# Layer 0 attention regrouped by four heads with transposed scores, and GpSimd's work scheduled anew

## The diff under test

Layer 0 attention works in 16 units, each for the four query heads that share a key head. A unit has 20 steps; a step takes one block of 128 keys for up to 256 queries of all four heads. The scores are made transposed, with the keys on the partitions, so the exponential's result feeds the value product with no transpose. The row maximum is still needed: a first score product in 38 pieces (chunks) with queries on the partitions is made for the next unit, between the steps of the running one, and VectorE reduces it. The negated maxima are split into three bfloat16 parts, transposed, copied, spread by DMA, and added into the transposed scores by a product with ones. A column of ones beside the values gives the sums. There are four key and query buffers and four buffers for the exponentials. GpSimd issues the loads of the next gate or up tile before it computes the present one, decodes three down chunks instead of five before layer 1 attention, and joins the barriers from number 6 on; before its threshold work it waits for barrier 5 of the others alone.

```diff
-DOWN_EARLY = 5
-POOL_JOINS = 4
+DOWN_EARLY = 3
+UNITS = 2 * KV
+STEPS = [(p, c) for p in range(NB // 2) for c in range(2 * p + 2)]
+NSTEP = len(STEPS)
+LAST_STEP = [max(s for s, (q, _) in enumerate(STEPS) if q == p) for p in range(NB // 2)]
...
+CHUNKS = max_chunks()
+NCHUNK = len(CHUNKS[0]) + len(CHUNKS[1])
+FIRST_AT, LAST_AT = 2, 17
...
+RING = 4
+GROUP_BUFFERS = 4
+POOL_JOINS = 6
...
+            def load(m, c, u):
+                q_d, am_d = ((gate_q, gate_am), (up_q, up_am))[m]
+                k, cols = u % 2, slice(u * DQ, (u + 1) * DQ)
+                pool.dma_start(b["q", k][:, :], q_d[bass.ts(c, P), cols]).then_inc(sem(f"dq_moved{k}"), 16)
+                for h in range(2):
+                    pool.dma_start(b["am", k][64 * h:64 * h + 64, :],
+                                   am_d[bass.ds(c * 2 + h, 1), cols].to_broadcast([64, DQ])).then_inc(sem(f"dq_moved{k}"), 16)
+            def tile(m, c, u, following):
+                if following:
+                    load(*following)
+                pool.wait_ge(sem(f"dq_moved{k}"), n * 64 + 48)
...
+            load(0, 0, 0)
+            for m in range(2):
+                with pool.Fori(0, KC - 1) as c:
                     for u in range(4):
-                        k, n = u % 2, (c + m * KC) * 2 + u // 2
-                        cols = slice(u * DQ, (u + 1) * DQ)
-                        pool.dma_start(b["q", k][:, :], q_d[bass.ts(c, P), cols]).then_inc(sem(f"dq_moved{k}"), 16)
-                        for h in range(2):
-                            pool.dma_start(b["am", k][64 * h:64 * h + 64, :],
-                                           am_d[bass.ds(c * 2 + h, 1), cols].to_broadcast([64, DQ])
-                                           ).then_inc(sem(f"dq_moved{k}"), 16)
-                        pool.wait_ge(sem(f"dq_moved{k}"), n * 64 + 48)
-                        nc.gpsimd.tensor_tensor(b["token"][:, :], b["token"][:, :], b["token"][:, :], ALU.mult)
-                        dequantise(pool, nc.gpsimd, b["q", k][:, :], b["am", k][:, :], b["res", k][:, :],
-                                   b["sign"][:, :], b["mag"][:, :], b["acc"][:, :])
-                        pool.dma_start(w_d[m][bass.ds(c, 1), :, cols].rearrange("a p n -> (a p) n"),
-                                       b["res", k][:, :]).then_inc(sem(f"dq_moved{k}"), 16)
+                        tile(m, c, u, (m, c, u + 1) if u < 3 else (m, c + 1, 0))
+                for u in range(4):
+                    tile(m, KC - 1, u, (m, KC - 1, u + 1) if u < 3 else (1, 0, 0) if m == 0 else None)
...
+        def over_units(eng, unit):
+            with eng.Fori(0, UNITS // GROUP_BUFFERS - 1) as t:
+                for k in range(GROUP_BUFFERS):
+                    unit(t * GROUP_BUFFERS + k, k, True)
+            for k in range(GROUP_BUFFERS):
+                unit(UNITS - GROUP_BUFFERS + k, k, k + 1 < GROUP_BUFFERS)
...
+            def load(u):
+                k, seq, g = u % GROUP_BUFFERS, u // KV, u % KV
+                if u >= GROUP_BUFFERS:
+                    eng.wait_ge(sem("st_done_0"), CREDIT + (u - GROUP_BUFFERS + 1) * NSTEP)
+                    eng.wait_ge(sem("max_done_0"), CREDIT + (u - GROUP_BUFFERS + 1) * NCHUNK)
...
+            def spread_max(u, half):
+                k = u % 2
+                eng.wait_ge(sem("max_turned_0"), CREDIT + 2 * u + half + 1)
+                for h in range(4):
+                    at = 32 * (h // 2)
+                    eng.dma_start(b["NM", k][at:at + 3, h % 2, half * 512:half * 512 + 512],
+                                  b["turned", half][3 * h:3 * h + 3, :]).then_inc(sem(f"nm_in{half}{k}_0"), 16)
...
+            def chunk(n, k, u):
+                j, lo, wide, heads = (CHUNKS[0] + CHUNKS[1])[n]
+                if n == 0:
+                    pe.wait_ge(sem(f"qk_in{k}_0"), (u - k + GROUP_BUFFERS) * (256 // GROUP_BUFFERS))
+                pe.wait_ge(sem("max_done_0"), CREDIT + u * NCHUNK + (n - 1))
+                diagonal = lo + wide == P * (j + 1)
+                for i, h in enumerate(heads):
+                    at = i * wide
+                    mm = nc.tensor.matmul(max_bank(n)[:, at:at + wide], b["Q", k][:, h, j * P:(j + 1) * P],
+                                          b["K", k][:, lo:lo + wide], start=True, stop=not diagonal)
+                    if diagonal:
+                        mm = nc.tensor.matmul(max_bank(n)[:, at + wide - P:at + wide], identb[:, :], causalb[:, :],
+                                              start=False, stop=True)
+                mm.then_inc(sem("s_done_0"), 1)
+            def turn_max(half, u, outs):
+                pe.wait_ge(sem("parts_ready_g"), CREDIT + 2 * u + half + 1)
+                pe.wait_ge(sem("o_normal_0"), CREDIT + outs)
+                pe.wait_ge(sem("max_turned_0"), CREDIT + 2 * u + half)
+                for j in range(4):
+                    mm = nc.tensor.matmul(banks[0:12, 7, j * P:(j + 1) * P], b["parts", half][:, j, :, :].rearrange("p h a -> p (h a)"),
+                                          identb[:, :], start=True, stop=True)
+                mm.then_inc(sem("max_in_psum_0"), 1)
+            def scores(s, k, u):
+                p, c = STEPS[s]
+                q0, wide = columns(s)
+                if s == 0:
+                    pe.wait_ge(sem(f"qk_in{k}_0"), (u - k + GROUP_BUFFERS) * (256 // GROUP_BUFFERS))
+                    pe.wait_ge(sem(f"nm_in0{k % 2}_0"), (u - k % 2 + 2) * 32)
+                if p == 2 and c == 0:
+                    pe.wait_ge(sem(f"nm_in1{k % 2}_0"), (u - k % 2 + 2) * 32)
+                pe.wait_ge(sem("p_ready_0"), CREDIT + u * NSTEP + (s - 1))
+                out = [score_banks(s)[:, a, :].rearrange("p (h q) -> p h q", h=2)[:, :, 0:wide] for a in range(2)]
+                for a in range(2):
+                    nc.tensor.matmul(out[a], b["ones"][32 * a:32 * a + 3, :], b["NM", k % 2][32 * a:32 * a + 3, :, q0:q0 + wide],
+                                     start=True, stop=False)
+                for a in range(2):
+                    mm = nc.tensor.matmul(out[a], b["K", k][:, c * P:(c + 1) * P], b["Q", k][:, 2 * a:2 * a + 2, q0:q0 + wide],
+                                          start=False, stop=(c < 2 * p))
+                if c >= 2 * p:
+                    for a in range(2):
+                        mm = nc.tensor.matmul(out[a][:, :, 0:P], causalb[:, :],
+                                              identb[:, :].rearrange("p (o q) -> p o q", o=1).to_broadcast([P, 2, P]),
+                                              start=False, stop=True)
+                mm.then_inc(sem("st_done_0"), 1)
+            def values(s, k, u):
+                p, c = STEPS[s]
+                q0, wide = columns(s)
+                if s == 0:
+                    pe.wait_ge(sem(f"v_in{k % 2}_0"), (u - k % 2 + 2) * 8)
+                if c == 0:
+                    pe.wait_ge(sem("ot_copied_0"), CREDIT + u * 4 + p)
+                pe.wait_ge(sem("p_ready_0"), CREDIT + u * NSTEP + (s + 1))
+                for h in range(4):
+                    mm = nc.tensor.matmul(OT_BANK[32 * h:32 * h + 32, 2 * P - wide:2 * P], b["V", k % 2][:, c, :],
+                                          b["PT", slot(s)][:, h, 0:wide], start=(c == 0), stop=(c == 2 * p + 1))
+                mm.then_inc(sem("av_done_0"), 1)
+            def rows(p, u, turned):
+                pe.wait_ge(sem("ot_copied_0"), CREDIT + u * 4 + (p + 1))
+                pe.wait_ge(sem("o_normal_0"), CREDIT + u * 4 + p)
+                pe.wait_ge(sem("max_turned_0"), CREDIT + turned)
+                for a in range(2):
+                    mm = nc.tensor.transpose(TURN_BANK[:, a * P:(a + 1) * P], b["OT", p % 2][:, a * P:(a + 1) * P], identf[:, :])
+                mm.then_inc(sem("rows_done_0"), 1)
+            def step(s, k, u, ahead, chunks):
+                for at in chunks[:1]:
+                    chunk(*at)
...
+            def exp(s, k, u):
+                q0, wide = columns(s)
+                act.wait_ge(sem("st_done_0"), CREDIT + u * NSTEP + (s + 1))
+                act.wait_ge(sem("av_done_0"), CREDIT + u * NSTEP + (s + 1 - RING))
+                nc.scalar.activation(b["PT", slot(s)][:, :, 0:wide],
+                                     score_banks(s).rearrange("p a (h q) -> p (a h) q", h=2)[:, :, 0:wide],
+                                     ACT.Exp).then_inc(sem("p_ready_0"), 1)
...
+            def largest(n, u):
+                j, lo, wide, heads = (CHUNKS[0] + CHUNKS[1])[n]
+                v.wait_ge(sem("s_done_0"), CREDIT + u * NCHUNK + (n + 1))
+                first, last = heads[0], heads[-1] + 1
+                dst = b["more"][:, first:last, j - 4:j - 3] if lo else b["max"][:, first:last, j:j + 1]
+                src = max_bank(n)[:, 0:wide * len(heads)].rearrange("p (h n) -> p h n", n=wide)
+                dve.tensor_reduce(dst, src, AX.X, ALU.max).then_inc(sem("max_done_0"), 1)
+            def split(half, u):
```

(268 more changed lines are left out.)

20 lines of the change are left out of this document (14 added, 6 removed).

## What the kernel has to compute

```python
# layer 0 attention (xn is the layer-normed input)
scores = jnp.einsum('bhsd,bhtd->bhst', xq, keys) * scale
scores = jnp.where(causal, scores, -jnp.inf)
probs = jax.nn.softmax(scores, axis=-1)
out = jnp.einsum('bhst,bhtd->bhsd', probs, values)
...
# layer 1 feed-forward weights
w = NF4_CODE[q.reshape(-1)]
w = w.reshape(-1, BLOCK) * absmax[:, None]      # BLOCK = 64
...
# layer 1 attention keeps the top 128 scores of a row
_, draft_indices = jax.lax.top_k(draft, num_remain)
```

## Where the time went without the edit

| What | us |
|---|---|
| median of 3 runs (6047.1 to 6060.88) | 6048.96 |
| profiled execution, its span | 6031.2 |
| busy PE, DVE, ACT, POOL | 3091.4, 3437.0, 2992.8, 3725.6 |
| layer 0 attention, its stretch | about 240 to 1375 |
| layer 0 output | about 1375 to 1449 |
| layer 1 projection | 1449 to 1656 |
| layer 1 attention | 1656 to about 5345 |
| GpSimd's 32 gate and up tiles end at | 1317.4 |
| GpSimd idle for their loads, 16 gate and 16 up tiles | 54.3 and 52.2 |
| GpSimd in the first down chunk | 1317.4 to 1376.5 |
| GpSimd in chunks 2 to 4 | 1449.4 to 1646.0 |
| GpSimd's first threshold work of layer 1 | 1671.1 |

### Its profile

One profiled execution on the slowest core, in us unless ns is written; L12 is line 12 of the kernel. 1 busy time (PEld: TensorE's weight loads), 2 busy tenths in 40 slices (PEclk: granted clock), 3 DMA queues, 4 the chain that ended last, 5 costly groups with the idle time before them and its releaser, 6 DMA issues.

```text
span 6031.2 us, 100564 instructions
## 1 busy us (share of the span) xinstructions
PE 3091.4 (51%) x22800; PEld 1807.0 (30%) x22800; DVE 3437.0 (57%) x8676; ACT 2992.8 (50%) x7070; POOL 3725.6 (62%) x10291
## 2 busy tenths in 40 slices
PE   6878888887612322232232233233242322369998
PEld 3455555554301211121121112122121211234443
DVE  5556666663555667567566656767667676630001
ACT  0145555551156655666665566666676666610000
POOL 7777777776667777777777777665656666400000
PEclk8889999998855655566566556566565666689999
DMA  2221212113300000000000000000000000020002
GB/s 73 66 56 45 51 41 50 48 39 74 87 17 10 10 19 10 10 16 13 10 10 19 10 10 17 8 8 14 8 14 7 8 14 7 3 89 7 7 0 63
DMA packets 352318, 161.05 MB, mean 27 GB/s; under 512 B 289200, under 2 KB 309936, under 8 KB 351824
## 3 DMA queue, kind: packets, MB, share of 16 engines
q1 hardware_dynamic: 273616, 115.32, 8.0%
q0 software_dynamic: 11648, 33.05, 1.8%
q10 hardware_dynamic: 66560, 8.39, 0.9%
HBM read 111.04 MB, written 45.61 MB: 26 GB/s over the span
## 4 chain that ended last, share of the span: by engine, by line
POOLq 25%; POOL 17%; issue 17%; PE 13%; DVE 2%; DMA 1%; DVEq 0%; ACT 0%; SPq 0%; ACTq 0%
PE banks L1234 6%; POOLq L793 5%; POOLq L395 4%; PE banks L1242 3%; POOLq L391 3%; POOL p L765 2%; POOL p L768 2%; PE banks L1170 1%; POOLq L856 1%; POOLq L808 1%; POOL lo L775 1%; PE banks L231 1%; POOL p L784 1%; POOLq L803 1%; POOLq L795 1%
## 5 line engine op out<-in xcount | busy, mean ns | idle before, releaser
L671 ACT ACTIVATE junk<-S,nt 128x256 bf16<-128x256 f32 (+6 forms) x1568 | 1280.5, 818 | 1027.6 <-POOLq L808 906.4
L550 PE MATMUL banks<-identf,P 128*128 128x128 f32 x4608 | 820.0, 312 | 1731.1 <-DVE P L1073 1675.2
L550 PEld LDWEIGHTS banks<-identf,P 128*128 128x128 f32 x4608 | 583.8, 161 | 1882.1 <-issue 1585.4
L942 DVE TENSOR_SCALAR_CACHE_REDUCE S<-banks 128x128 f32<-128x128 f32 (+7 forms) x512 | 382.5, 753 | 572.5 <-PE banks L537 571.1
L535 PE MATMUL banks<-K,Q 128*128 128x512 bf16 (+3 forms) x1536 | 498.0, 385 | 360.4 <-DMA K<-qkT 294.1
L620 ACT ACTIVATE PT<-banks 128x512 f32<-128x512 f32 (+3 forms) x1024 | 460.2, 478 | 317.4 <-PE banks L550 311.1
L567 PE MATMUL banks<-PT,V 128*32 128x128 f32 x9216 | 602.5, 300 | 25.1 <-ACT PT L620 24.9
L1073 DVE SCALAR_TENSOR_TENSOR P<-S,theta,E 128x128 f32<-128x128 f32 (+7 forms) x512 | 439.7, 862 | 189.5 <-issue 88.4
L563 PE MATMUL banks<-PT,zeroV 128*32 128x128 f32 x1536 | 211.5, 368 | 590.8 <-ACT PT L620 522.3
L638 ACT ACTIVATE P<-banks,nmax 128x128 f32<-128x128 f32 (+7 forms) x512 | 377.1, 737 | 274.7 <-DVE nmax L913 220.3
L913 DVE TENSOR_REDUCE nmax<-banks 128x1 f32<-128x128 f32 (+7 forms) x512 | 386.4, 755 | 173.1 <-PE banks L537 126.8
(11 more groups left out here) (230 smaller groups left out, 7695.4 us busy)
## 6 DMA issues: line engine op xcount, KB each, us to landing
Q<-qkT SPq DMA_DIRECT2D x512, 64.0 KB, 2.1
K<-qkT SPq DMA_DIRECT2D x512, 32.0 KB, 1.9
qkT<-parts SPq DMA_DIRECT2D x96, 160.0 KB, 2.4
attended<-O ACTq DMA_DIRECT2D x64, 128.0 KB, 2.5
o<-attended SPq DMA_DIRECT2D x32, 256.0 KB, 3.4
gate_up_weights<-dq_res POOLq DMA_DIRECT2D x32, 224.0 KB, 2.3
w_gu<-gate_up_weights SPq DMA_DIRECT2D x14, 512.0 KB, 9.0
xin<-in_x SPq DMA_DIRECT2D x16, 256.0 KB, 2.8
```

What stands on the lines that cost most here:

```text
L550: mm = nc.tensor.transpose(pt_ps(m)[:, c, :], b["P", n % 2][:, at:at + P], identf[:, :])
L671: nc.scalar.activation(b["junk", (n + k) % 2][:, 0:cols], b["S", k][:, r, x:x + cols], func, accum_out=b[result, k][:, r, j:j + 1], **more ...
L942: dve.tensor_scalar(b["S", k][:, r, x:x + width(j)], s_ps(n)[:, 0:width(j)], 1.0, None, ALU.mult, ALU.max, accum_out=b["max", k][:, r, j:j ...
```

## Expected

GpSimd was taken to set the start of layer 1 attention: first threshold work 266 us sooner, 43 us given back in the waves, 6049 - 266 + 43 = 5826 us; predicted 5830 us, 8 in 10 between 5790 and 5900.

## Timing with the edit

The kernel now needs 2.4% less time.

The changed kernel takes 5905.27 us (median of 4 runs, 5885.68 to 5908.9) against 6048.03 us for the kernel before on the same chip. The ratio is 0.9755, with a 95% interval of 0.9736 to 0.9775, so 2.45% faster. The ratio is not that of the two medians, which lie 143 us apart (0.9764); the two profiled executions (6031.2 and 5900.2 us) differ by 131 us. The measured median lies 5 us above the upper end of the predicted 5790 to 5900 us.

What follows compares the result with a forecast made beforehand.

Steps and rivals of the forecast that it cites:

- Two strands meet at the start of layer 1 attention, and GpSimd's will be the later one: Start of layer 1 attention: engines arrive at about 1220 to 1370 us, GpSimd's third early chunk ends at about 1397.
- Layer 0 attention in 700 to 850 us: Layer 0 attention: 16 units, TensorE at 40 to 50 us each, plus the fill and stalls around the turned maxima.
- Loading ahead saves the 106.5 us for which GpSimd idled before its tiles: GpSimd's gate and up tiles: idle 54.3 and 52.2 us saved, so they end near 1211 us instead of 1317.4.
- Two down chunks moved into the waves cost 43 us: Layer 1 attention: a pair of waves takes 235 us with decoding, 213 without; two more such pairs cost about 43 us.
- Three early chunks at 59 to 65 us each: GpSimd after its gate and up tiles: three down chunks at 59 to 65 us each, to about 1397 us.
- The strongest way to the other side, an attention bound by its chains at over 1150 us: Layer 0 attention: dependent steps take over 1150 us, engines arrive as late as before, total 6095 us; slower by over 0.3%: 0.03.

## Looking back

### Why the prediction was right, and where a term was off

The forecast was 5830 us, 8 in 10 between 5790 and 5900, by way of GpSimd setting the start of layer 1 attention. The kernel took 5905.27 us where it took 6048.03 before. The mechanism and the way of the change were right; the time is at the upper edge of the range, 5 us above it, since one term of the sum failed.

The words used below: GpSimd decodes the gate and up weights in 32 tiles, then the down weights in chunks, some of them early (before layer 1 attention) and the others during its waves; its first threshold work marks the start of what layer 1 attention waits for. A DRAIN is the instruction by which its code lets a step begin only after the one before it is done.

The main cause of the 2.45%: GpSimd is free for layer 1 attention 155 us sooner (third down chunk done at 1491.3 us, where the fifth was done at 1646.0), and the other engines, by the shorter layer 0 attention, arrive soon enough to use it. Most of the 155 us come from decoding two chunks fewer. Some 9 us come from the barrier at which GpSimd had stood between the second and the third chunk, and only 9 us from the tiles, which ended at 1308.0 instead of 1317.4 us. The first threshold work moved from 1671.1 to 1496.0 us, 175 us: 20 us more than the 155, mostly since GpSimd had stood 15 us for ScalarE's first scores before and no longer does. The new attention with GpSimd's work left as it was took 6040.34 us, ratio 0.9996; GpSimd's changes with the old attention took 6058.87 us, ratio 1.0029. Each part alone is worth nothing or less, and both together take 143 us off the median.

- **Two strands meet at the start of layer 1 attention, and GpSimd's will be the later one.** Right. ScalarE stood idle 90 us until GpSimd's first threshold was ready, and with one early chunk instead of three the start came 109 us sooner and the kernel took 5844.88 us.
- **Layer 0 attention in 700 to 850 us.** A little over the upper end: 857 us, from 1135. TensorE was busy 759 us of it, 47 us for each of the 16 units, inside the 40 to 50 us that were estimated, and the other 98 us are waits and idle time. It cost nothing, since the other engines reached layer 1 attention 113 us before GpSimd began its first threshold work. That the miss did no harm is due to GpSimd being later still.
- **Loading ahead saves the 106.5 us for which GpSimd idled before its tiles.** This is the step that failed, and no rival in the prediction stood for it. The tiles ended at 1308.0 us, not near 1211, so the first threshold work came at 1496.0 us instead of the forecast 1405. That is 91 us late; the time is only 75 us above the forecast 5830, because the forecast took differences of the profile off the median, and the two profiles differ by 131 us where the medians differ by 143. With loads issued ahead, the DRAIN behind the first computing instruction of a tile lasted until the last load had landed (7.55 us where the scale loads landed after 7.0 and 7.4, 3.28 us where they landed after 3.1 to 3.2). The idle time in front of the second instruction rose from 20.9 to 101.7 us. With the loads put back the kernel took 5925.68 us, ratio 0.9806 against 0.9755, so loading ahead brings 0.5%, 26 us between the profiles. With the first nine DRAINs of a tile replaced by semaphore waits it took 5788.06 us (0.9579), and with those semaphores but no load ahead 5911.9 us (0.9769): there the same loads ahead bring 1.9 points.
- **Another toll that was left out: the new attention makes GpSimd's tiles end later.** With the new attention and GpSimd's work as before, GpSimd was busy 993 us until the tiles' end, as before, but waited 121.5 us for its loads instead of 106.5, and the tiles ended at 1332.1 us instead of 1317.4. With GpSimd's changes and the old attention they ended at 1285 us, and with the new attention at 1308.0. So by these kernels the new attention costs 15 to 23 us at the tiles' end and loading ahead gains 24 to 32 there, numbers no surer than the 13 us by which the tiles' end of one and the same program differed between two profiles. The loads take longer beside the new attention (scale loads of the up tiles 3.7 us in the median against 3.1), whose stretch has the DMA engines busy 28% of the time instead of 20%; that the one makes the other is likely, but no run shows it apart. The Trainium skill, page "DMA: Bandwidth & Descriptors", section "Anatomy of one DMA", fits a DMA from GpSimd as about 2.0 us plus its bytes over 436e3 per us. For the 229,376 bytes of codes that a tile loads, that is an estimate of 2.5 us. The loads of these codes were slower in the changed kernel, 2.8 us at the least, 3.4 in the median and 8.6 at the most, and the measured times decide.
- **Two down chunks moved into the waves cost 43 us.** Right: from the first threshold work to the end the profiles differ by 44 us, and by 45 us more when only one chunk was early. With the old attention it was 36 us.
- **Three early chunks at 59 to 65 us each.** Right: they ran from 1308.3 to 1491.3 us, 61 each.
- **The strongest way to the other side, an attention bound by its chains at over 1150 us.** It did not come: TensorE was busy 89% of the stretch. The likely reason, which no run tests, is that the maxima of the next unit lie between the products of the running one.

### What to carry to other kernels

When two strands meet at a barrier, each gain is capped by the other strand: find the time at which either could be ready, and change them together. A load issued ahead hides little if the engine that issues it then stands at a step that ends only with the landing, as the DRAIN did here; look at where the idle time went, not only at whether the named wait is gone. An "issue" gap of varying length right behind DMA issues on GpSimd deserves a comparison with the landing times.

### What the runs showed of the hardware

On GpSimd a DRAIN behind DMA issues lasted until those loads had landed: 3.28 us where they landed after 3.1 to 3.2 us, 7.55 us where they landed after 7.0 and 7.4. Later in a tile it lasted about as long as the instruction it followed (0.65 us in the median behind one of 0.56 to 0.57 us, 1.21 us behind one of 1.14). Waiting on a semaphore that the instruction itself raises showed no such wait and was also the shorter step: 0.64 us from one 128x448 instruction with one input to the next, against 0.72 us. That the DRAIN waits for each outstanding load by design, and not for something that ends at the same time, is not shown. What is shown is that its end follows the landing of the loads, and not that of the store before them, and that the gap is gone when the DRAIN is.
